# Gammas, last rows and biases loaded as one-partition rows and spread by TensorE, first scales one by one

### What does this kernel compute?

```python
x = x + 0.5 * ffn(layernorm(x), ...)   # block 1
x = x + attention(layernorm(x), ...)   # block 2, 8 groups
x = x + 0.5 * ffn(layernorm(x), ...)   # block 3, the weights of block 1

def ffn(x):
    h = rmsnorm(x) * gamma1
    q = h @ Wq + bq                             # 256 x 256
    kv = (h @ Wdown + bdown) @ Wup + bup        # 256 x 64, then 64 x 512
    k, v = split(kv)                            # 16 heads of 16
    x = x + softmax(q k^T / 4 over the heads of one token) v @ Wo + bo
    h2 = rmsnorm(x) * gamma2
    gate = softmax(h2 @ Wg + bg)                # 8 experts
    return x + einsum("td,edf,te->tf", h2, We, gate)
```

### What was edited?

- gamma1, the last rows of Wdown and Wq and their biases are loaded as rows of one partition. Before, gamma1 came with its features on the partitions, the last gamma and the last rows came as copies on all 128 partitions, and the biases went to partition 127 of a zeroed tile.
- TensorE turns gamma1 into two columns ("columns") and spreads the last rows over the partitions ("spread"), by products with rows of ones: `to_all` (all ones), `to_most` (all but the last), `to_end` (-1 at the last, which brings in the bias). VectorE's fold reads that result from PSUM, and has no separate step that adds the bias.
- ScalarE scales one row of one partition where it scaled two tiles of 128 partitions.
- GpSimd computes the scales of the first sequence in two steps, first row 1 (`norm_first`), then row 0 (`norm_outer`), in place of both at once.
- One multiplication of the bias of Wup moves from VectorE into ScalarE's copy.
- The loads' order changes, and so do the durations, `SOONER`, `FIRST` and `SAME` (a bonus for a narrow piece on TensorE that follows a narrow one) given to the scheduler, which changes the order of all engines over the whole kernel.

```diff
-            put("DVE", (430, 1050)[n], ("fold", n), ("load", n), ("last", 0))
+            put("DVE", (490, 1030)[n], ("fold", n), ("load", n), ("mask", 0), ("spread", n))
...
+    put("PE", 200, ("columns", 0), ("rows", 0))
+    put("DVE", 150, ("mask", 0), ("columns", 0))
+    put("ACT", 480, ("last", 0), ("rows", 0))
+    put("PE", 640, ("spread", 0), ("last", 0))
+    put("PE", 2560, ("spread", 1), ("last", 0))
...
-SOONER = {"turn_out": 57600, "gateT": 57300, "oT": 50800, "add": 46700, "attend": 43700, "expand_P": 33200, "q_zero": 31600,
...
-FIRST = {0: 2000, 6: 20000, 7: 10000}
-SAME = 0
+SOONER = {"oT": 58300, "gateT": 57100, "add": 23300, "q_zero": 20300, "hT": 18200, "expand_P": 15400, "out_turn": 12500,
...
+FIRST = {0: 5000, 2: 5000, 7: 10000}
+SAME = 8000
...
+                if name == "columns":
+                    e.wait_ge(s_const, 2)
+                    e.wait_ge(l_rows, 48)
+                    for kk in range(KC):
+                        ins = e.matmul(psum[:, 2, kk:kk + 1], g_row[:, kk * P:(kk + 1) * P], to_all[:, 0:1], start=True, stop=True)
+                    ins.then_inc(s_gam, 1)
+                elif name == "spread":
+
+                    cols = (slice(0, L), slice(L, L + D))[k]
+                    e.wait_ge(s_last, 1)
+                    e.wait_ge(l_end, 32)
+                    product(e, psum[:, 3 * k, cols], [(to_all, last[:, cols])])
+                    product(e, psum[:, 3 * k + 1, cols], [(to_most, last[:, cols]), (to_end, b_row[:, cols])]).then_inc(s_spread, 1)
...
                     e.wait_ge(load, 16)
-                    e.wait_ge(s_last, 1)
+                    e.wait_ge(s_spread, k + 1)
+                    e.wait_ge(own.sem, own.n)
                     for kk in range(KC):
                         ins = e.scalar_tensor_tensor(out=w[:, kk, :], in0=w[:, kk, :], scalar=gam[:, 0, kk:kk + 1],
-                                                     in1=last[kk][:, cols], op0=ALU.mult, op1=ALU.subtract)
-                    own.step(ins)
-                    e.wait_ge(l_rows, 32)
-                    e.wait_ge(own.sem, own.n)
-                    ins = e.tensor_tensor(w[:, 1, :], w[:, 1, :], b_rows[:, cols], ALU.add)
+                                                     in1=psum[:, 3 * k + kk, cols], op0=ALU.mult, op1=ALU.subtract)
                     ins.then_inc(s_fold, 1)
...
-                    for kk in range(KC):
-                        ins = e.activation(last[kk], last_raw, ACT.Copy, scale=g_last[:, kk:kk + 1])
-                    ins.then_inc(s_last, 1)
+                    e.wait_ge(l_rows, 48)
+                    e.activation(last, last_raw, ACT.Copy, scale=g_row[:, D - 1:D]).then_inc(s_last, 1)
...
+                        own.step(e.tensor_scalar(r[:, 1, :], m[:, :, 1], 1.0 + RMS_EPS, LN_EPS * RMS_EPS, ALU.mult, ALU.add))
+                        own.step(e.tensor_scalar(nm[:, 2, :], m[:, :, 0], -1.0, 1.0, ALU.mult, ALU.mult))
+                    else:
+                        own.step(e.tensor_scalar(r[:, 0, :], m[:, :, 1], 1.0, LN_EPS, ALU.mult, ALU.add))
+                    e.wait_ge(own.sem, own.n)
+                    own.step(e.tensor_tensor(r[:, n, :], r[:, n, :], half_neg[:, 0:NT], ALU.pow))
...
             load_x(e, 0)
+            e.dma_start(g_row, a["L0_ffn_gamma1"].rearrange("(o n) -> o n", o=1)).then_inc(l_rows, 16)
+            e.dma_start(last_raw[:, 0:L], a["L0_ffn_Wdown"][D - 1:D]).then_inc(l_rows, 16)
+            e.dma_start(last_raw[:, L:], a["L0_ffn_Wq"][D - 1:D]).then_inc(l_rows, 16)
+            e.dma_start(b_row[:, 0:L], a["L0_ffn_bdown"].rearrange("(o n) -> o n", o=1)).then_inc(l_end, 16)
+            e.dma_start(b_row[:, L:], a["L0_ffn_bq"].rearrange("(o n) -> o n", o=1)).then_inc(l_end, 16)
             e.dma_start(raw_d, a["L0_ffn_Wdown"].rearrange("(k c) n -> c k n", c=P)).then_inc(l_wd, 16)
-            e.dma_start(gam[:, 0, :], a["L0_ffn_gamma1"].rearrange("(k c) -> c k", c=P),
-                        allow_slow_non_contiguous=True).then_inc(l_gam1, 16)
-            e.dma_start(g_last[:, 0:1], a["L0_ffn_gamma1"].rearrange("(c o) -> c o", o=1)[D - 1:D].to_broadcast([P, 1])).then_inc(l_last, 16)
-            e.dma_start(last_raw[:, 0:L], a["L0_ffn_Wdown"][D - 1:D].to_broadcast([P, L])).then_inc(l_last, 16)
-            e.dma_start(last_raw[:, L:], a["L0_ffn_Wq"][D - 1:D].to_broadcast([P, D])).then_inc(l_last, 16)
             e.dma_start(raw_q, a["L0_ffn_Wq"].rearrange("(k c) n -> c k n", c=P)).then_inc(l_wq, 16)
```

More of the change, by code:

```diff
@@ L93, in put @@
         steps[step] = (engine, ns, after)
-    for s, landed in enumerate((4600, 12000, 15600, 18400)):
+    for s, landed in enumerate((4400, 12000, 16500, 18500)):
         put("SP", landed, ("tokens", s))
@@ L98, in all_steps @@
         put("SP", 4000 + 1000 * s, ("tokens", s), ("we_lo", 1, 3) if s < 6 else ("rest_lo", 10))
-    for n, (landed, hi, lo) in enumerate(((5000, 300, 300), (7500, 650, 720), (9200, 650, 0), (10500, 650, 720),
-                                          (13000, 650, 1300), (13500, 250, 250), (28500, 1900, 1100), (30500, 1900, 1100),
+    for n, (landed, hi, lo) in enumerate(((5600, 300, 300), (7000, 650, 1300), (7700, 650, 0), (9500, 650, 1700),
+                                          (12700, 650, 1300), (13200, 250, 250), (22500, 1900, 1250), (24500, 1900, 1250),
                                           (3000, 650, 1300), (4000, 650, 1300), (5000, 650, 1300))):
@@ L110, in all_steps @@
             put("POOL", lo, ("rest_lo", n), ("split_hi", n))
-    put("SP", 6700, ("rows", 0))
-    put("DVE", 250, ("mask", 0), ("rows", 0))
-    put("ACT", 850, ("last", 0), ("mask", 0))
+    put("SP", 4600, ("rows", 0))
+    put("PE", 200, ("columns", 0), ("rows", 0))
[3 more added lines that the diff above has]
+    put("PE", 2560, ("spread", 1), ("last", 0))
     for n in range(4):
@@ L122, in all_steps @@
         put("DVE", 1730, ("stats", s), ("x1_base", s - 4, 1), ("wo", s - 2, 1), ("tokens", s), ("max", 2 * units - 1) if s > B else None, *((("a_add", 2 * (s - B) + 1), ("v", B - 1, 1)) if s >= B else ()))
-        put("POOL", 2730, ("norm", s), ("stats", s))
+        norm = ("norm", s) if s else ("norm_first", 0)
+        put("POOL", 2730 if s else 1520, norm, ("stats", s))
+        if not s:
+            put("POOL", 1520, ("norm_outer", 0), norm)
         for p in range(NT // 2):
-            put("POOL", 1070, ("xs", s, p), ("norm", s), ("hT", s - 1, p))
+            put("POOL", 1070, ("xs", s, p), norm, ("hT", s - 1, p))
         for p in range(NT // 2):
@@ L160, in all_steps @@
             put("DVE", 610, ("oT_lo", s, p), ("oT_hi", s, p))
-            put("POOL", 2420, ("x1_base", s, p), ("norm", s), ("half", s - 1, before), ("xs2", s - 1, before),
+            put("POOL", 2420, ("x1_base", s, p), norm if s else ("norm_outer", 0), ("half", s - 1, before), ("xs2", s - 1, before),
                 ("score", 2 * units) if s >= B else None)
@@ L265 @@
 NARROW = ("scores", "attend")
-SOONER = {"turn_out": 57600, "gateT": 57300, "oT": 50800, "add": 46700, "attend": 43700, "expand_P": 33200, "q_zero": 31600,
-          "kv": 19100, "x1_base": 9600, "rms2": 7700, "h2_hi": 7700, "wo": 4700, "square": 4000, "xs": 2600, "hT": 2300,
-          "gate_copy": 2000, "turn_probs": -1000, "scores": -1000, "down": -2300, "xs2": -2800, "ysum": -3700,
-          "rest_lo": -5900, "kv_turn": -15400, "oT_hi": -23800, "top": -28000, "half": -53800, "stats": -54400}
-FIRST = {0: 2000, 6: 20000, 7: 10000}
-SAME = 0
+SOONER = {"oT": 58300, "gateT": 57100, "add": 23300, "q_zero": 20300, "hT": 18200, "expand_P": 15400, "out_turn": 12500,
+          "split_lo": 9700, "split_hi": 9300, "top": 8400, "x1_base": 4000, "y": 3000, "exp": 2000, "turn_probs": 1900,
+          "scores": 1200, "h2T": 1100, "xs": 1000, "mult": 900, "norm": -500, "down": -1900, "hT_lo": -3800, "oT_hi": -4000,
+          "at": -12500, "q_turn": -26700, "kv_turn": -43200, "stats": -77700}
+FIRST = {0: 5000, 2: 5000, 7: 10000}
+SAME = 8000
 def all_orders(steps, B, units):
@@ L434, in macaron @@
         gam = sbt(ctx, "gam", [P, 2, KC])
-        g_last = sbt(ctx, "g_last", [P, KC])
-        no_last = sbt(ctx, "no_last", [P, 1])
+        no_last = sbt(ctx, "no_last", [P, KC])
         bgate = sbt(ctx, "bgate", [2 * E, 1])
@@ L441, in macaron @@
         l_x = [sem(f"l_x{b}") for b in range(B)]
-        l_wd, l_gam1, l_last, l_wq, l_rows, l_bias, l_wu = (sem("l_" + n) for n in ("wd", "gam1", "last", "wq", "rows", "bias", "wu"))
+        l_wd, l_rows, l_wq, l_end, l_bias, l_wu = (sem("l_" + n) for n in ("wd", "rows", "wq", "end", "bias", "wu"))
         l_wo, l_wg, l_gam2, l_bgate, l_abq, l_bout, l_bval = (sem("l_" + n) for n in ("wo", "wg", "gam2", "bgate", "abq", "bout", "bval"))
@@ L448, in macaron @@
         dve_own, act_own, pool_own = (Chain(sem(n)) for n in ("dve_own", "act_own", "pool_own"))
-        s_const, s_blank, s_pad, s_consts_dve, s_gam, s_last, s_fold, s_hi, s_lo, s_rest, s_we = (
```

(77 more changed lines are left out.)

### What does the profiler show before the change?

The page is one execution under the profiler, slowest core; times in us unless marked ns, Lnnn a source line. Parts: engine busy times, 40 slices in busy tenths (PEclk is TensorE's granted clock), DMA queues, the critical chain, the costliest instruction groups (busy, mean ns, idle before and its releaser), DMA issues.

```text
span 1054.5 us, 28213 instructions
## 1 busy us (share of the span) xinstructions
PE 989.8 (94%) x11216; PEld 774.9 (73%) x11216; DVE 814.4 (77%) x1235; ACT 670.4 (64%) x1395; POOL 789.3 (75%) x807
## 2 busy tenths in 40 slices
PE   3889999999999989999999999888999999999997
PEld 2678888887878866666666666457788788888885
DVE  6777777787776469999999999986787777877642
ACT  3766575576764357777778777664765665676542
POOL 6978587695774549899899899996786685768444
PEclk9899999999999999999999999997999999999999
DMA  6030000000000000000000000000000000000001
GB/s 208 3 111 1 2 2 2 1 2 2 2 2 1 1 1 2 2 2 2 2 2 2 2 1 2 2 1 2 2 1 22 22 2 22 21 3 21 2 21 41
DMA packets 8409, 14.37 MB, mean 14 GB/s; under 512 B 2389, under 2 KB 6102, under 8 KB 8280
## 3 DMA queue, kind: packets, MB, share of 16 engines
q1 hardware_dynamic: 8280, 12.57, 3.4%
HBM read 8.37 MB, written 4.19 MB: 12 GB/s over the span
## 4 chain that ended last, share of the span: by engine, by line
PE 76%; DVE 10%; POOL 5%; issue 5%; ACT 3%; DMA 1%; SPq 0%; POOLq 0%; DVEq 0%; ACTq 0%
PE psum L478 51%; PE psum L839 5%; PE psum L849 4%; PE psum L865 4%; DVE late L1136 3%; DVE oT L1130 3%; PE psum L651 3%; PE psum L640 3%; PE psum L731 1%; PE psum L765 1%; PE psum L741 1%; PE psum L750 1%; PE psum L691 1%; POOL kvx L1496 1%; POOL kvx L1423 1%
## 5 line engine op out<-in xcount | busy, mean ns | idle before, releaser
L478 PE MATMUL psum<-we,h 128*128 128x512 f32 x1536 | 386.1, 397 | 0.2
L478 PEld LDWEIGHTS psum<-we,h 128*128 128x128 f32 x1536 | 279.5, 188 | 57.9 <-issue 1.2
L1454 POOL TENSOR_TENSOR late<-late 128x512 f32<-128x512 f32 x64 | 83.2, 1299 | 129.4 <-ACT late L1278 129.4
L1328 ACT ACTIVATE kvx<-psum 128x1024 f32<-128x1024 f32 x128 | 131.2, 1026 | 64.8 <-PE psum L849 63.0
L1278 ACT ACTIVATE late<-psum,gate 128x256 f32<-128x256 f32 x256 | 106.4, 469 | 96.0 <-PE psum L478 47.6
L1130 DVE TENSOR_REDUCE oT<-psum 128x128 fp32r<-128x1024 f32 x128 | 154.5, 1218 | 15.1 <-PE psum L839 14.7
L1104 DVE SCALAR_TENSOR_TENSOR X<-psum,gate,X 128x256 f32<-128x256 f32 x256 | 122.5, 479 | 51.1 <-PE psum L478 42.9
L1136 DVE TENSOR_REDUCE late<-kvx 128x256 f32<-128x2048 f32 x64 | 145.6, 2274 | 0.2 <-POOL kvx L1496 0.2
L1496 POOL TENSOR_TENSOR kvx<-kvx,late 128x2048 f32<-128x2048 f32 x32 | 125.9, 3934 | 19.9 <-ACT late L1335 19.9
L1496 POOL TENSOR_TENSOR late<-kvx,late 128x2048 f32<-128x2048 f32 x32 | 125.2, 3912 | 16.4 <-ACT late L1335 16.4
L849 PE MATMUL psum<-oT,neg_id 128*128 128x512 f32 x256 | 89.3, 429 | 14.9 <-DVE oT L1130 14.5
(11 more groups left out here) (153 smaller groups left out, 1940.1 us busy)
## 6 DMA issues: line engine op xcount, KB each, us to landing
X<-in_L_attn_hidden_states SPq DMA_DIRECT2D x8, 512.0 KB, 5.7
out<-X SPq DMA_DIRECT2D x8, 512.0 KB, 2.7
X<-in_L_ffn_We SPq DMA_DIRECT2D x2, 1024.0 KB, 10.3
kvx<-in_L_ffn_Wq SPq DMA_DIRECT2D x1, 256.0 KB, 6.9
kvx<-in_L_ffn_Wup SPq DMA_DIRECT2D x2, 128.0 KB, 4.7
kvx<-in_L_ffn_Wo SPq DMA_DIRECT2D x1, 256.0 KB, 5.7
X<-in_L_attn_Wk SPq DMA_DIRECT2D x1, 256.0 KB, 3.0
X<-in_L_attn_Wq SPq DMA_DIRECT2D x1, 256.0 KB, 3.3
```

The lines of the kernel that those rows point to most:

```text
L478: ins = e.matmul(out_ap, l, r, start=(n == 0), stop=(n == len(terms) - 1))
L1328: e.activation(a_ex[u % EXR][:, queries(g), :], heads(g), ACT.Exp, scale=float(D) ** -0.5).then_inc(a_exp, 1)
L1454: own.step(e.tensor_tensor(y[:, 0:2, :], y[:, 0:2, :], y[:, 2:4, :], ALU.add))
```

### How long did it take before?

| | before |
|---|---|
| time, median of 3 runs | 1054.99 us (1053.96 to 1056.66) |
| profiled execution, its own time | 1056.41 us |
| its span | 1054.5 us |
| PE (TensorE matmul) busy | 989.8 us, 94% |
| DVE (VectorE) busy | 814.4 us, 77% |
| POOL (GpSimd) busy | 789.3 us, 75% |
| ACT (ScalarE) busy | 670.4 us, 64% |
| granted TensorE clock, mean | 0.983 |

### Faster or slower?

The kernel needs nearly the same time, 0.36% less.

The changed kernel took 1052.14 us (median of 9 runs, 1050.81 to 1053.39), the kernel before 1055.67 us beside it (9 runs). The ratio is 0.9964, with a 95% interval of 0.9952 to 0.9976: 3.5 us less. The profiled execution of after took 1051.06 us itself, with a span of 1049.2 us. So the traces are read for places, and the medians for the size.

A forecast was written before the change was run, and what follows sets the result against it. The prediction took TensorE to bound the kernel almost everywhere, so that a delay at its start is paid in full unless given back later. It summed 1055.0 - 5 + 1 = 1051.0 us, with a range of 1046.5 to 1056.0 us.

The forecast's parts named there:

- the broadcast rows held up the start: Opening: first weight product waits until 18.01 us behind Wq's row, landing at 9.35; with one-partition rows, folds begin near 7.
- the tokens were said to decide the first weight product: Opening: halved power brings tokens 1.0 to 1.3 us forward, to about 10.5; first weight product at about 13, 5 sooner.
- TensorE's spreading: Opening, before the first weight product: TensorE gets some 3 us of spreading.
- the new order was put at 0, give or take 3 us: Whole kernel: the new order of all engines changes the time by 0, give or take 3 us.
- 1 us given back from 40 to 60 us, to waits for GpSimd: From 40 to 60 us: GpSimd, busy 17.39 of 20 us, holds back about 1 us with expansions and expert splits.
- The way to the slower side: Nearly full engines, as from 600 to 750 us: misplaced pieces lose 9 us, giving about 1060 us; slower by over 0.3%: 0.13.

### Why the prediction came out as it did

The prediction of 1051.0 us met 1052.14 us; 3.5 us were gained of 4.0 forecast. The direction and the size held. Four steps behind the sum did not, and that they nearly cancelled is luck.

**Main cause.** The first sequence's kv product (the one with Wup that gives keys and values), and with it the first scores (keys with queries), start earlier (27.37 to 19.88 us, and 34.90 to 27.89 us), and TensorE, nearly full from 60 us to the end, passes part of that lead on: 4.9 us at the attention block, between the two profiled executions. Both the new loads and operations and the new order bring it: the new operations in the old order took 1053.00 us (ratio 0.9982), the old operations in the new order 1052.40 us (0.9977), beside 1054.64 us of before. The two need each other's surroundings: with the new opening and the old order behind it, the kernel took 1054.10 us (0.9993), and with only two pieces of VectorE's work put back in the changed kernel, 1056.60 us (1.0007), both beside 1055.03 us.

**Open: the clock's share.** Among the executions with a mean granted clock of 0.987 or 0.988 the median is 1054.6 us for the kernel before (20 of 32) and 1053.0 us for the changed one (5 of 9). That is 1.6 us, where the medians beside each other differ by 3.5; what lies between goes with the clock and with which runs of the kernel before are taken, and is not separated. The new order alone left TensorE's idle time up to the attention block at 27.8 us and shortened its busy time by 2.8 us on as many products; 538 products stand ahead of the first expert product for 605 before, so fewer fall between 25 and 40 us, where the clock was low. That this makes its gain is argued and was not isolated.

**Right: the broadcast rows held up the start.** The row of Wq written to 128 partitions landed at 9.35 us; as a row of one partition it is in use at 4.65 us. The folds begin at 7.22 us, where about 7 was said. In either order the first weight product followed the loads and operations: 18.0 and 17.8 us with the old ones, 14.8 and 14.4 us with the new. The page of before counts 2389 packets under 512 B, that of after 1817. The Trainium skill, "DMA: Bandwidth & Descriptors", section "Rules for kernel authors", says that a last dimension that isn't contiguous becomes one descriptor per element. By that rule gamma1, which came one element to a partition and now comes as one row, accounts for part of the fall; no run loaded it alone.

**Wrong: the tokens were said to decide the first weight product.** It was put at 13 us and came at 14.39, and the scales computed one by one were said to bring the tokens 1.0 to 1.3 us forward. With both scales computed at once again the tokens came 0.74 us later, the first weight product moved by 0.13 us, and the kernel took 1052.43 us (0.9969), no measurable loss. What decides is the weights' work on VectorE and ScalarE: the fold of Wq starts at 9.88 us, behind TensorE's spreading, and the splits of Wq and Wup follow on both engines, so that the tokens' high part starts at 12.72 us and their low part at 13.57, although TensorE had turned them by 9.72 + 2.08 = 11.80.

**Wrong in size: TensorE's spreading.** Some 3 us were said; the columns and the spreading take 5.2 us (0.98 and 4.18). TensorE would have been idle then, as before it did nothing until 10.65 us, but the spreading is not hidden: VectorE waits 0.96 and 1.46 us for it ahead of the two folds. The products of after with 256 columns, in float32 for the spreading (two records to a product) and in the rounded form for the queries (busy us, mean ns of one record):

```profile
L484 PE MATMUL psum<-kvx 1*128 1x256 f32 x6 | 2.9, 647 | 0.0
L484 PE MATMUL psum<-wq,hT 128*128 128x256 f32 x384 | 53.7, 291 | 1.5 <-DVE hT L990 1.3
```

The three float32 products are busy for 0.97 us each, the rounded ones for 0.14 us each. The Trainium skill, "FP8 and Floating Point Precision", section "TensorE Precision Notes", says that true FP32 takes four passes through the array. From that the ratio would be 4 (an estimate); here it is 6.9 by busy time, and 4.4 by the records' own lengths (two of 647 ns for one of 291).

**Wrong: the new order was put at 0, give or take 3 us.** Alone it gave 2.4 us. The prediction looked for its effect where the engines are fullest, from 600 to 750 us, and did not compare it with the opening, where the split of Wup at 26.20 us stood behind work that nothing needed so soon. The prediction did name that wait and said that it would come 5 us sooner; with the new operations in the old order the kv product behind it came 3.7 us sooner, and with both changes 7.5 us.

**Wrong: 1 us given back from 40 to 60 us, to waits for GpSimd.** From the first scores to the first expert product TensorE was idle 5.2 us before (29.90 - 24.75) and 5.3 us after (29.31 - 24.02), and from there to the attention block 1.9 and 2.2 us. The lead shrinks by 2.7 us in that second stretch because 69 products more stand in it, not for waits. What did stand against the earlier start is the spreading: up to the attention block TensorE's idle time fell by 8.2 us, and 5.2 us of that went into it. That leaves 3.0 of the 4.9 us of lead there; the other 1.9 us are shorter busy time of the other products.

**The way to the slower side**, pieces misplaced where several engines are nearly full, did not happen. From the last of the attention block's score products on `kvcs` to the last expert product it took 391.9 us before (654.6 to 1046.5) and 392.6 us after (649.2 to 1041.8). Over all eight kernels it took 389.9 to 393.5 us, and neither order was the shorter one throughout.

### What carries over to other kernels?

A shorter path to one input is worth only as much as the order behind it can take up: here a 7.4 us earlier kv product was worth almost nothing while the next scores stood behind another sequence's work. When two kernels differ in order, compare them at a mark that has the same work ahead of it; the first product of a kind may not be one. When a change comes with a new order, cross the two (new work in old order, old work in new order) before crediting either. And a value needed on all partitions, but loaded once, can come as one row and be spread by an idle TensorE; price that spreading from a row of the same number form.

### What did the runs show of the hardware?

- An earlier start does not spare the low clock at the opening, it only moves it. In the kernel before and in all seven others the granted clock from 20 to 40 us has a mean of 0.74. Before, it was 1.00 from 20 to 25 us (TensorE busy 4.18 of 5 us), 0.87 from 25 to 30, and 0.50 (1.2 of 2.4 GHz) from 30 to 35; after, TensorE was busy 5.00 us from 15 to 20 and 2.53 us from 20 to 25, and the clock was 0.50 from 25 to 30 and from 30 to 35 us.
- The granted clock of a profiled execution does not sort the kernels, though within one kernel it goes with the time (next point): its mean is 0.993 with the split of Wup moved in the old order (span 1051.0 us) and 0.990 in the changed kernel (1049.2 us). From 55 to 60 us before shows 0.66 and after 1.00, after TensorE had been busy 3.49 us from 50 to 55 in before and 2.80 us in after; what that is worth was not isolated.
- The same kernel varies from run to run by up to 8 us, twice the effect studied, and the granted clock goes along: with the new operations in the old order the four executions with 0.992 to 0.996 took 1049.11 to 1051.13 us, and the one with 0.982 took 1057.30 us. Two stretches of low clock stand in all eight profiles, one between 20 and 40 us and one between 700 and 725 us. The second is of unequal length: before, the clock was 0.50 from 710 to 725 us, and in the changed kernel from 705 to 710 us alone.
